# Attention score matmuls with the 256-column head first, and layer-norm scales of the third block's convolution made for two images at a time

## The diff under test

In `logits` the order inside a pass is another: group 1 before group 0, and within group 1 head 3 first, in the mask matmuls and in the score matmuls. In the convolution `c2_stats` takes two images at once (q is a pair) and also adds the small constants, on VectorE; `c2_scale` on GpSimd is one power of eight numbers for a pair and runs for even images only; `c2_place` uses alternating buffers for the centred image. VectorE's statistics run seven images ahead of the slot and not five, in the slots where image j + 7 is odd, and the wait on GpSimd's progress is looser. In the table of the feed-forward stage ahead, the first four images' statistics are at units 8 and 10 (they were at 8, 9, 10 and 11), the one power for images 0 and 1 at unit 11 (11 and 13), and the two images' normalisation at 12 and 13 (12 and 14).

```diff
--- before.py
+++ after.py
@@ -520,7 +520,7 @@
     dict(weights=(None, 1, 5, 9), tokens=(None, None, 2, 6), logits=(None, None, 2, 6), rank=(None, None, 3, 7),
          exps=(None, 0, 3, 7), hits=(None, None, 3, 8), combine=(None, 0, 4, 8), back=(6, 10, 14, None), add=(7, 11, 15, None),
          stats=(None, None, None, 2), moments=(None, None, None, 3), scale=(None, None, 0, 4), centre=(None, None, 0, 4),
-         norm=(None, None, 1, 5), image_stats=(8, 9, 10, 11), image_scale=(11, 13), image_norm=(12, 14)),
+         norm=(None, None, 1, 5), image_stats=(8, 10), image_scale=(11,), image_norm=(12, 13)),
     dict(weights=(None, 8, 20, 36), tokens=(None, 3, 14, 30), logits=(None, 4, 15, 31), rank=(None, 5, 16, 32),
          exps=(None, 6, 17, 33), hits=(None, 6, 17, 33), combine=(None, 7, 18, 34), back=(22, 38, 54, None),
          add=(23, 39, 55, None), stats=(None, None, 6, 22), moments=(None, None, 7, 23), scale=(None, None, 8, 24),
@@ -1211,13 +1211,13 @@
     def logits(i, t, fixed, moving, done):
 
 
-        for g in range(2):
-            for h in range(4):
+        for g, heads in ((1, (3, 0, 1, 2)), (0, (0, 1, 2, 3))):
+            for h in heads:
                 r = slice(32 * h, 32 * h + 32)
                 lo, w = span_of(g, h, t)
                 pe.matmul(m.ps[:, h, at_of(g, h):at_of(g, h) + w], m.place[r, g, t * P:(t + 1) * P],
                           m.unseen[r, g, lo:lo + w], start=True, stop=True)
-            for h in range(4):
+            for h in heads:
                 r = slice(32 * h, 32 * h + 32)
                 lo, w = span_of(g, h, t)
                 ins = pe.matmul(m.ps[:, h, at_of(g, h):at_of(g, h) + w], fixed[r, i % RING, g, t * P:(t + 1) * P],
@@ -1544,40 +1544,44 @@
 
 
 
-def c2_stats(dve, m, s, i):
+def c2_stats(dve, m, s, q):
+
     o = m.dve_order
-    k = 2 * (i % 4)
-    for t in range(2):
-        ins = dve.bn_stats(m.stats[:, k + t, :], m.X[:, 2 * i + t, :])
+    k = 4 * (q % 4)
+    for t in range(4):
+        ins = dve.bn_stats(m.stats2[:, k + t, :], m.X[:, 4 * q + t, :])
     o.then_apart(ins, m)
-    for t in range(2):
-        ins = dve.bn_aggr(m.mv[:, k + t, :], m.stats[:, k + t, :])
-    ins.then_inc(s.c2_mv, 1)
-
-
-def c2_scale(pool, m, s, i):
-    k = 2 * (i % 4)
-    wait_apart(pool, m, s.c2_mv, i + 1)
-    pool.tensor_scalar(m.veps[:, 0:2], m.mv[:, k:k + 2, 1], 1e-6, 1.0, ALU.add, ALU.mult)
-    m.pool_order.then(pool.tensor_scalar(m.veps[:, 2:4], m.mv[:, k:k + 2, 1], float(C), 1e-30, ALU.mult, ALU.max))
-    m.pool_order.then(pool.tensor_tensor(m.rstd[:, 0:4], m.veps[:, 0:4], m.minus_half[:, 0:4], ALU.pow))
+    for t in range(4):
+        ins = dve.bn_aggr(m.mv2[:, k + t, :], m.stats2[:, k + t, :])
+    o.then_apart(ins, m)
+    var = m.mv2[:, k:k + 4, 1].rearrange("p (i t) -> p i t", i=2)
+    dve.tensor_scalar(m.veps2[:, q % 4, :, 0, :], var, 1e-6, None, ALU.add)
+    dve.tensor_scalar(m.veps2[:, q % 4, :, 1, :], var, float(C), 1e-30, ALU.mult, ALU.max).then_inc(s.c2_mv, 1)
+
+
+def c2_scale(pool, m, s, q):
+    wait_apart(pool, m, s.c2_mv, q + 1)
+    pair = lambda x: x.rearrange("p i a t -> p (i a t)")
+    m.pool_order.then(pool.tensor_tensor(pair(m.rstd2[:, q % 2, :, :, :]), pair(m.veps2[:, q % 4, :, :, :]),
+                                         m.minus_half[:, 0:8], ALU.pow))
 
 
 def c2_place(pool, m, s, i):
-    k = 2 * (i % 4)
-    m.pool_order.then(pool.tensor_tensor(m.xc[:, 0:2, :], m.X[:, 2 * i:2 * i + 2, :],
-                                         bcast(m.mv[:, k:k + 2, 0:1], [P, 2, C]), ALU.subtract))
+    k = 2 * (i % 8)
+    xc = m.xc[:, 2 * (i % 2):2 * (i % 2) + 2, :]
+    m.pool_order.then(pool.tensor_tensor(xc, m.X[:, 2 * i:2 * i + 2, :],
+                                         bcast(m.mv2[:, k:k + 2, 0:1], [P, 2, C]), ALU.subtract))
     if i >= 2:
         pool.wait_ge(s.c2_nt, i - 1)
     for a in range(2):
-        ins = pool.tensor_tensor(m.an[:, i % 2, :, a, :], m.xc[:, 0:2, :],
-                                 bcast(m.rstd[:, 2 * a:2 * a + 2].unsqueeze(2), [P, 2, C]), ALU.mult)
+        ins = pool.tensor_tensor(m.an[:, i % 2, :, a, :], xc,
+                                 bcast(m.rstd2[:, i // 2 % 2, i % 2, a, :].unsqueeze(2), [P, 2, C]), ALU.mult)
     ins.then_inc(s.c2_xn, 1)
 
 
 def c2_slots(steps, also):
 
-    for j in range(-3, IMAGES + 2):
+    for j in range(-4, IMAGES + 2):
         for step, lead in steps:
             if 0 <= j + lead < IMAGES:
                 step(j + lead)
@@ -1683,9 +1687,10 @@
 
 def c2_dve(dve, nc, m, s):
     def stats(i):
-        if i >= 4:
-            dve.wait_ge(s.c2_xn, i - 3)
-            c2_stats(dve, m, s, i)
+        if i >= 4 and i % 2:
+            if i > 7:
+                dve.wait_ge(s.c2_xn, i - 7)
+            c2_stats(dve, m, s, i // 2)
 
     def least(i):
 
@@ -1723,13 +1728,14 @@
         elif j == 13:
             combine(0)
 
-    c2_slots([(least, 0), (linear, 0), (add, -1), (stats, 5)], also)
+    c2_slots([(least, 0), (linear, 0), (add, -1), (stats, 7)], also)
 
 
 def c2_pool(pool, nc, m, s):
     def norm(i):
         if i >= 2:
-            c2_scale(pool, m, s, i)
+            if i % 2 == 0:
+                c2_scale(pool, m, s, i // 2)
             c2_place(pool, m, s, i)
 
     scale, centre, norm_tokens = ffn_pool_norm(pool, m, s, 2)
@@ -2083,6 +2089,10 @@
         m.mv = sb("mv", [P, ST, 2])
         m.veps = sb("veps", [P, ST])
         m.rstd = sb("rstd", [P, ST])
+        m.stats2 = sb("stats2", [P, 16, 6])
+        m.mv2 = sb("mv2", [P, 16, 2])
+        m.veps2 = sb("veps2", [P, 4, 2, 2, 2])
+        m.rstd2 = sb("rstd2", [P, 2, 2, 2, 2])
         m.xc = sb("xc", [P, ST, C])
         m.xn = sb("xn", [P, ST, C])
         m.fstats = sb("fstats", [P, ST, 6])
```

## The computation

```python
logits = jnp.einsum('bhdp,bhdlp->bhlp', q_flat, k_nb)
attn = jax.nn.softmax(logits, axis=2)
out_i = jnp.einsum('bhlp,bhdlp->bhdp', attn, v_nb)
```

```python
sim = ... jax.nn.relu(dots / denom)
tx = jnp.einsum('oc,bcq->boq', W, xf) + bias[None, :, None]
out = jnp.einsum('bpq,boq->bop', sim, tx)
```

## Baseline

| what | value |
|---|---|
| time, median of 3 runs | 894.55 us (893.32, 894.55, 900.33) |
| the profiled execution | 893.4 us, its span 891.5 us |
| busy share of the span | PE 87%, DVE 56%, POOL 48%, ACT 45% |
| attention stage, score passes | 64, from 201.9 to 386.1 us |
| third block's convolution on TensorE | from 472.1 to 529.8 us |

### One profiled run, no edit

How to read it: one execution, slowest core, us unless ns; L and a number is a source line. 1 busy time by engine, 2 the same in 40 slices (tenths; PEclk the granted TensorE clock), 3 DMA queues, 4 the chain that set the end, 5 groups by cost and what they waited for, 6 DMA issues and landing times.

```text
span 891.5 us, 16275 instructions
## 1 busy us (share of the span) xinstructions
PE 779.4 (87%) x5575; PEld 377.2 (42%) x5575; DVE 502.2 (56%) x1792; ACT 398.8 (45%) x742; POOL 424.8 (48%) x549
## 2 busy tenths in 40 slices
PE   5777689998899999887878899898999999898896
PEld 2322322345566666662226763232332326553231
DVE  5999866535455554545764554666465455445553
ACT  2001066644355555435454453453343334656563
POOL 2667456664233333413568835544635452106544
PEclk9999989999899999977799989999999999969999
DMA  9610033320000000002350013222222300002334
GB/s 183 112 35 9 13 99 98 99 93 1 3 1 2 3 2 2 3 1 89 129 164 5 1 57 113 80 85 65 97 86 83 94 15 2 1 6 91 106 96 135
DMA packets 48692, 52.55 MB, mean 59 GB/s; under 512 B 18832, under 2 KB 27172, under 8 KB 48612
## 3 DMA queue, kind: packets, MB, share of 16 engines
q1 hardware_dynamic: 47588, 50.46, 20.0%
q0 software_dynamic: 1024, 1.05, 0.6%
HBM read 49.78 MB, written 1.70 MB: 58 GB/s over the span
## 4 chain that ended last, share of the span: by engine, by line
PE 58%; DVE 15%; POOL 9%; issue 9%; ACT 4%; DMA 2%; SPq 1%; POOLq 0%; DVEq 0%; ACTq 0%
PE ps L692 18%; PE ps L697 11%; PE ps L1223 5%; DVE best L392 3%; PE ps L1268 3%; DVE code L395 3%; PE ps L1218 2%; PE ps L1122 2%; PE ps L620 2%; POOL rstd L1563 2%; PE ps L1191 2%; DVE work L941 1%; ACT work L815 1%; PE ps L1832 1%; POOL xn L1573 1%
## 5 line engine op out<-in xcount | busy, mean ns | idle before, releaser
L697 PE MATMUL ps<-work,down 128*64 128x512 f32 x576 | 158.0, 628 | 12.3 <-POOL work L1064 8.8
L692 PE MATMUL ps<-xT,wall 64*128 64x512 f32 x576 | 163.7, 650 | 2.6 <-DVE code L395 1.5
L941 DVE TENSOR_TENSOR work<-aq,ps 128x512 f32<-128x512 f32 x128 | 82.2, 684 | 96.0 <-PE ps L692 91.4
L815 ACT ACTIVATE work<-ps,b1t 128x512 f32<-128x512 f32 x160 | 100.3, 684 | 75.5 <-PE ps L692 75.3
L1057 POOL TENSOR_TENSOR work<-xT,cwb 128x512 f32<-128x512 f32 x64 | 81.3, 1273 | 90.8 <-PE ps L692 76.1
L810 ACT ACTIVATE aq<-ps 128x512 f32<-128x512 f32 x128 | 69.5, 595 | 121.9 <-PE ps L692 121.9
L1076 POOL TENSOR_TENSOR work<-work 128x512 f32<-128x512 f32 x56 | 71.1, 1269 | 63.3 <-DVE work L967 61.7
L692 PEld LDWEIGHTS ps<-xT,wall 64*128 64x128 f32 x576 | 52.1, 197 | 100.1 <-issue 97.2
L967 DVE SCALAR_TENSOR_TENSOR work<-ps,b1t,cwb 128x512 f32<-128x512 f32 x64 | 47.9, 748 | 66.4 <-PE ps L697 47.8
L692 PE MATMUL ps<-work,wall 64*128 64x512 f32 x256 | 72.6, 644 | 10.4 <-DVE work L941 5.3
L283 PE MATMUL ps<-mt,xf 128*128 128x512 f32 x128 | 63.7, 622 | 16.7 <-DVE code L395 16.2
(11 more groups left out here) (229 smaller groups left out, 1397.4 us busy)
## 6 DMA issues: line engine op xcount, KB each, us to landing
cwb<-weight_rows SPq DMA_DIRECT2D x320, 128.0 KB, 3.0
wall<-in_L_ffn_w_dram SPq DMA_DIRECT2D x4, 512.0 KB
wall<-in_L_ffn_W_dram SPq DMA_DIRECT2D x4, 256.0 KB
out_dram<-tokens SPq DMA_DIRECT2D x8, 128.0 KB, 2.5
tokens<-in_x_dram SPq DMA_DIRECT2D x1, 896.0 KB, 6.4
ak<-in_L_conv_emb_dram SPq DMA_DIRECT2D x2, 256.0 KB, 3.5
zq<-in_L_conv_emb_dram,code POOLq DMA_INDIRECT x32, 2.4
down<-in_L_ffn_W_dram SPq DMA_DIRECT2D x2, 256.0 KB
```

Of the source, the lines that this page charges most:

```text
L692: ins = pe.matmul(m.ps[:, bank + half, :], m.wall[r, at + g * P:at + (g + 1) * P], x[r, :], start=True, stop=True)
L697: ins = pe.matmul(m.ps[half * C:half * C + C, bank, :], m.down[l][:, n % G, :], m.hid[:, n % 3, half, :], start=start, stop=True, skip_gro ...
L815: act.activation(m.hid[:, n % 3, half, :], m.ps[:, 2 * (n % 2) + half, :], ACT.Gelu, bias=bias)\
L941: dve.tensor_tensor(m.hid[:, n % 3, half, :], m.silu[:, n % 2, half, :], m.ps[:, 2 + half, :], ALU.mult)\
```

## Forecast, written ahead of the run

The prediction took a closed attention ring, paced by score passes, and TensorE's waits for GpSimd in the third convolution as bounds; 4.0 + 2.1 = 6.1 us off 893.4 gave 887.3, plus half of 1.15 us: 888.0 us, range 884 to 893.

## On the chip

Faster: a run takes 0.65% less time than it did.

The changed kernel took a median of 891.97 us (20 runs, 886.7 to 898.93), the kernel before on the same chips 898.25 us (20 runs, 893.32 to 909.43): ratio 0.9935, 95% interval 0.9916 to 0.9954. The change is worth some 4 to 6 us of 898: faster by less than 1%, as forecast. The profiled execution took 890.49 us with a span of 888.5 us; before it was 893.4 and 891.5.

What follows compares the result with a forecast made beforehand.

Steps and rivals of the forecast that it cites:

- the sum: Whole kernel: 4.0 us from the score passes plus 2.1 from the third convolution, 6.1 us off the profiled 893.4, giving 887.3.
- Change 1: Attention score passes: group 1 and head 3 first shorten a pass by 0.067 us, 4.0 us over 60 passes.
- Its ring: Attention stage: pass, bank readers and next pass follow without slack, four passes an image; 11.01 us an image becomes 10.74.
- head 3's chain: Score pass: head 3's mask, two 256-column halves, then group 0's mask and halves sum to 0.887 us, where it was 0.954.
- the fourth term: Score pass: head 3's group 0 mask and first half together take 0.221 us, weight loading included.
- the rival that their number sets the end of a pass: Score pass: number of loadings, not head 3, sets its end; only change 2 is left, 892.4 us; chance 0.13.
- The rival that the heads are coupled: Score pass: short heads end no earlier than head 3, so a pass saves 0.03 us; total 890.5 us; chance 0.14.
- Change 2: Third block's convolution: paired scales shorten GpSimd's turn, so TensorE waits less for images 11 and 12; 2.1 us.
- VectorE's lumps: Third convolution, rival: lumped small instructions make `least` 0.8 us late and take back change 2; 890.5 us; chance 0.08.
- The waits for weight rows: Feed-forward stage ahead: waiting for weight rows covers GpSimd's moved steps, costed at nothing; without it up to 1.6 us counts.
- Slower by the clock: Rival: TensorE less busy, granted clock falls to 1.2 GHz, 3.3 us each; three more falls give 898 us; chance 0.05.

Runs made afterwards that it cites:

- the second set: The changed kernel run once more against the kernel before (`both_again`): 891.63 us, ratio 0.9956.
- masks_first: The changed kernel with both groups' masks issued ahead of both groups' scores; does not compute the reference: 890.33 us (one run).
- g0_mask_last: The changed kernel with group 0's score issued first and its mask added on it; profiled run 889.15 us.
- head_first_only: The changed kernel with group 0 first again, head 3 first only within group 1: 893.79 us (one run) beside 895.85 us.
- pairs_only: The changed kernel with the old score-pass order, keeping the scales for two images at a time: 893.96 us, ratio 0.9974 to the kernel before.
- group_first_only: The changed kernel with group 1 first but heads in the order 0, 1, 2, 3: 894.45 us (one run) beside 895.85 us.
- warm_tail: The changed kernel with more dummy matmuls behind the last three images of attention: 892.15 us, ratio 0.9958.
- moments_early: The changed kernel with VectorE's first moments of the feed-forward norm one slot earlier, ahead of the lump: 892.25 us, ratio 0.9958.
- order_only: The kernel before with only the new order of the score pass: 896.02 us, ratio 0.9986.
- both_again: The changed kernel once more, beside its two parts, against the kernel before: 891.63 us, ratio 0.9956.
- g0_mask_last_timed: The same kernel as `g0_mask_last`, timed against the kernel before: 889.69 us against 898.03, ratio 0.9893.
- masks_last: The changed kernel with the score first and its mask added on it in both groups: 894.98 us (one run).

## Afterwards

### Why the prediction was right, and where it was wrong

**The forecast of 888.0 us** is 4.0 us under the median of 891.97 and 3.6 under the second set's 891.63. The forecast was a gain of 0.7% (888.0 for 894.55) and the two sets gave 0.65% and 0.44%. The profiled run is 890.49 us where the sum gave 887.3. That the number came so near is in part luck: the stages show 3.8 us where the sum had 6.1, which is the second set's 0.44% and not the first set's 0.65%.

**Change 1, "0.067 us a pass", 4.0 us: the mis-sized term.** Its ring was right (a pass shorter by x makes the image shorter by 4x: 0.087 = 4 x 0.022), its mechanism too (head 3's loading hidden behind its own 256 columns but for 0.01 us, heads 0 to 2 not held), but a pass gained 0.024 us, 1.4 us in all. Term by term head 3's chain was forecast as 0.107 + 0.213 + 0.213 + 0.221 + 0.133; the starts inside the pass give 0.107 + 0.225 + 0.217 + 0.247 + 0.133 = 0.929, against 0.954 before. The 256-column halves are 0.016 us longer than forecast. The main miss is the fourth term: I took mask and first half from the 128-column heads of group 1, 0.221 us, for heads with 160 columns, and called the loading included. With 160 columns it is 0.25 (295.06 to 295.31). The loading I thought hidden "behind a 256-column stream" was only the first of two; the second, between group 0's halves, stands behind a mask of 0.07 us and stayed outside. `masks_first` moved it, `g0_mask_last` removed it, and then the pass fell by a further 0.042 us. The 4.0 us were there, but not with this order. `g0_mask_last` has as many loadings in a pass as the change and a shorter pass, so the rival that their number sets the end of a pass falls too.

**The rival that the heads are coupled** gave a pass 0.03 us shorter, near what came, and is yet refuted: the masks and first halves of heads 0 to 2 in group 0 begin at 294.86 and 294.93 while head 3's half, begun at 294.84, streams until 295.06. The Trainium skill, page "TensorE: Matmul & The Clock Gate", section "The mechanism", has matmuls keep their program order in starts and ends. The trace doesn't agree for the starts of these 32-row tiles: head 3's score is issued first, and in the earlier trace rows's counterpart above the 128-column heads start at 294.58, ahead of it (294.62 by its own record, which the merged row counts among its four). The ends are modelled in the records, so no run shows them directly; `head_first_only`, where the signal on a shorter matmul issued last came no earlier than that on the longer one, fits the rule for the ends. A right number from a wrong mechanism: without the look inside the pass it would have been taken as borne out.

**Change 2, 2.1 us: right.** Measured 2.36 us from image 0 to image 15. Image 11 without a wait, as said; image 12 with 0.42 us for the 0.6 forecast; the lump 1.42 us for 1.45; the moments end at 498.9 for 498.5, GpSimd's scale at 500.9 for 500.5, image 12 at 507.29 for 507.05. `least` comes late behind the lump (0.66 us at 498.80), and up to image 15's turning TensorE never waits for it; behind that it waits once, 0.67 us at 519.91, and before it was 0.74 us. VectorE's lumps took nothing back. The waits for weight rows at the end of the second block's feed-forward stage hide GpSimd there as said; after the change its last product still waits 1.16 us for them:

```profile
470.20 1.26 POOL L1064 TENSOR_TENSOR work<-work,cwb 128x512 f32<-128x512 f32 x1 [1.16 <-DMA cwb<-weight_rows]
```

**What the sum didn't have: the stretches that the change doesn't touch.** From the first pass's start to the last one's the change's profile takes 180.81 us where before took 183.50, 2.69 less: 1.4 by the ring, and the rest goes with the fall of the clock that before had at 373.87 and the change has not. That fall belongs to the execution and not to the order: two executions of the kernel `g0_mask_last` take 179.86 us with such a fall (at 369.95) and 178.13 without. Windows of the kernel before, then of the change (length, busy time by engine, granted clock, DMA share, GB/s): that fall, the long stretch at half clock behind it, and the second block's feed-forward part from its first to its last pair of matmuls of line 738.

```profile
373.87:377.28 3.41, 3.41 (x30) 2.76 (x33) 0.55 (x2) 0.60 (x1) 1.69 (x3) 0.50 0.00 0
390.94:408.01 17.07, 14.16 (x84) 9.67 (x86) 8.77 (x66) 3.96 (x7) 2.23 (x3) 0.50 0.01 2
410.60:462.90 52.30, 40.66 (x149) 12.64 (x148) 36.08 (x138) 27.87 (x42) 27.33 (x26) 0.87 0.43 138
```

```profile
389.18:409.66 20.48, 17.12 (x90) 10.40 (x90) 9.15 (x67) 6.36 (x11) 2.89 (x3) 0.50 0.06 15
410.00:464.40 54.40, 39.52 (x150) 12.41 (x148) 32.76 (x142) 28.02 (x42) 28.31 (x24) 0.91 0.42 132
```

The half-clock stretch is 3.4 us longer, and the feed-forward part takes 54.4 us where it took 52.3, at a higher mean clock. It would be easy to say that 2 us of what the passes save are given back here; the other profiles don't bear it out. With passes as long as before this part takes 51.75 us (`head_first_only`), 53.23 (`pairs_only`) and 54.92 (`group_first_only`); with the change's passes 53.30 (`warm_tail`), 54.07 (`moments_early`), 54.45 (`order_only`) and 55.49 (`both_again`). And two executions of one kernel, `g0_mask_last` and `g0_mask_last_timed`, differ by 4.9 us in it:

```profile
407.50:460.90 53.40, 41.05 (x149) 12.65 (x148) 33.21 (x142) 27.99 (x43) 28.77 (x24) 0.87 0.43 135
...
404.70:463.00 58.30, 45.15 (x149) 13.98 (x148) 34.55 (x142) 28.14 (x43) 27.90 (x24) 0.80 0.38 123
```

So whether anything is given back there is not shown, and what makes this part longer or shorter stays open. The profile's 2.99 us less of span are a sum of such pieces: 1.41 more ahead of the first pass, where nothing was changed, 2.69 less in the passes, 1.78 more from the last pass to image 0 of the third convolution, 2.36 less there, and 1.13 less behind it. One profile for each kernel can't test the total; the ring and the turnings can be read from it, since they repeat to 0.1 us from profile to profile.

**The rivals' totals** are counted from 894.55 us and the forecast from 893.4 plus 0.6, so they stand 0.5 us too high beside it (4.0 us off is 890.0 and not 890.5). Nothing above turns on that.

**Slower by the clock** did not come; the spread of the runs goes with the clock: the change's 20 runs go from 886.7 us at a mean granted clock of 0.960 to 898.93 at 0.942.

### What to carry to other kernels

Where a group of tiles of unequal length runs side by side, try the longest at the very front and see what its next weight load hides behind: here two f32 loads of a tile began at least 0.11 us apart, and a bf16 mask that streams for 0.07 ahead of an f32 score was too short to cover that. Take a duration from a row of the same shape; 0.03 us from a narrower tile, counted 60 times, was the largest part of the error here. Ask of a rival whose number came true whether its mechanism did. And before a difference between two profiles in an untouched stretch is given a cause, look how far that stretch differs between two executions of one kernel: here up to 4.9 us, more than the whole gain of the stages.

### What the runs showed of the hardware that was not expected

- Successive f32 weight loads of one 32-row tile begin at least 0.11 us apart. Behind a mask of 160 columns, which streams in 0.07, the halves of the next score stand 0.04 us further apart than the stream (0.178 for 0.136); behind a mask of 256 columns (0.11 us) nothing of that is left (`masks_last`, 0.138). A first half of 256 columns does not take the 0.04 us up (`masks_first`, 0.256 for 0.217).
- The order in which matmuls on different 32-row tiles are issued is not the order in which they start: head 3's score, issued first, starts at 294.62, those of heads 0 to 2 at 294.58.
- With the same starts of all matmuls in a pass, VectorE's wait ended 0.05 us later when the signal stood on a short tile's matmul issued last than when it stood on the long one (`head_first_only`, ring 11.16 us for 11.01). The cause is open.
